# Quantization's last pass and the layer norm's root moved to GpSimd, token units moved out of the norm stage

## The diff under test

- The last pass of each unit's quantization (times the block scale) goes from VectorE to GpSimd (`rescale`), which puts bf16 grid values times scale into the output buffer. VectorE's last rounding pass now writes bf16 into the square's buffer, and a third scale buffer is added.
- In the norm stage GpSimd computes the reciprocal root as a power; ScalarE's root, its table, and VectorE's reciprocal go. Weights are cast by GpSimd's DMA and not by copies; there are five token buffers and not three. TensorE's norm matmul comes after the next projection and not before it.
- No token unit is quantized in the norm stage. The attention has 12 token units (before: 4), the feed-forward 4 (before: 8, and 4 were in the norm stage). GpSimd normalizes them (`load_normal`).
- In the feed-forward, a unit's rounding follows directly in the same turn, not after the next unit. The first queries' transposed load is issued before the down weights' units.

```diff
-X_NOW = [2, 6, 10, 14]
-X_ATT = [0, 1, 3, 4]
-X_FFN = [5, 7, 8, 9, 11, 12, 13, 15]
+X_ATT = [0, 1, 2, 3, 4, 5, 6, 7, 8, 9, 10, 11]
+X_FFN = {1: 12, 3: 13, 5: 14, 7: 15}
...
# SyncE
             def load(k):
-                e.wait_ge(s_qo, k - 2)
+                if k >= 3:
+                    e.wait_ge(s_q, k - 2)
                 e.dma_start(out=win[k % 3][:, 0:UNITS[k][3]], in_=unit_rows(k)).then_inc(d_win[k % 3], 16)
             def put(k):
-                e.wait_ge(s_qo, k + 1)
+                e.wait_ge(s_f, k + 1)
...
-            for k in range(KA, KF):
+            for k in range(KF):
                 if k == UNIT_OF[("g", 0, 0)]:
                     e.wait_ge(s_main, N_MAIN)
                 if k == UNIT_OF[("d", 0, 0)]:
                     e.wait_ge(s_sco, event(VO_AT[3]) + 1)
+                    load_xqT(0)
                 put(k)
                 if k + 3 < KF:
                     load(k + 3)
-            load_xqT(0)
...
# GpSimd
+            def rescale(k):
+                F = UNITS[k][3]
+                NB = F // 16
+                dst, done, before = out_of(k)
+                e.wait_ge(s_q, k + 1)
+                if before:
+                    e.wait_ge(done, before)
+                e.tensor_tensor(out=dst[:, 0:F].rearrange("p (b w) -> p b w", w=16),
+                                in0=Mb[k % 2][:, 0:F].rearrange("p (b w) -> p b w", w=16),
+                                in1=scl[k % 3][:, 0:NB].unsqueeze(2).broadcast_to([128, NB, 16]),
+                                op=ALU.mult).then_inc(s_f, 1)
...
+                e.wait_ge(s_mv, p + 1)
+                e.tensor_scalar(out=sd[:, c], in0=mv[:, c, 1], scalar1=1e-5, scalar2=1.0, op0=ALU.add,
+                                op1=ALU.mult).then_inc(s_sd, 1)
+                e.tensor_scalar(out=nmr[:, c], in0=mv[:, c, 0], scalar1=-1.0, scalar2=1.0, op0=ALU.mult,
+                                op1=ALU.mult).then_inc(s_nm, 1)
+                e.wait_ge(s_sd, p + 1)
+                e.tensor_tensor(out=rstd[:, c], in0=sd[:, c], in1=powr[:, 0:2], op=ALU.pow).then_inc(s_rs, 1)
...
+                if p in (1, 2, 4, 5):
+                    j = (1, 2, 4, 5).index(p)
+                    e.dma_start(out=Wq_b[j][:, :, :], in_=Wq_view[:, 4 * j:4 * j + 4, :]).then_inc(d_wqj[j], 16)
...
+            def load_normal(k):
+                t = UNITS[k][1]
+                e.wait_ge(d_win[k % 3], 16 * (loads_before(k) + 1))
+                e.tensor_scalar(out=win[k % 3][:, :], in0=win[k % 3][:, :], scalar1=nmr[:, t:t + 1],
+                                scalar2=rstd[:, t:t + 1], op0=ALU.add, op1=ALU.mult).then_inc(s_xn, 1)
...
                     square(k)
+                    if k > 0:
+                        rescale(k - 1)
+                    if UNITS[k + 2][0] == "x":
+                        load_normal(k + 2)
...
# VectorE, attention
-                    to_grid(k)
-                    if k > KA:
-                        from_grid(k - 1)
+                    block_max(k)
+                    inverted = block_inverse(k, block_scale(k))
+                    if k > 0:
+                        round_off(k - 1, round_up(k - 1))
+                    to_unit(k, inverted)
...
# VectorE, feed-forward
-                to_grid(k)
-                if k > KF:
-                    from_grid(k - 1)
+                block_max(k)
+                to_unit(k, block_inverse(k, block_scale(k)))
                 if kind == "h" and g0 == 0 and t >= 2:
                     add(t - 2)
-            from_grid(NU - 1)
+                round_off(k, round_up(k))
```

More of the change, by code:

```diff
@@ L31 @@
 VO_AT = [3, 4, 5, 6]
-X_NOW = [2, 6, 10, 14]
-X_ATT = [0, 1, 3, 4]
-X_FFN = [5, 7, 8, 9, 11, 12, 13, 15]
-UNITS = [("x", t, 0, D) for t in X_NOW]
-KA = len(UNITS)
-UNITS += [("x", t, 0, D) for t in X_ATT]
+X_ATT = [0, 1, 2, 3, 4, 5, 6, 7, 8, 9, 10, 11]
+X_FFN = {1: 12, 3: 13, 5: 14, 7: 15}
+UNITS = [("x", t, 0, D) for t in X_ATT]
 UNITS += [("g", i, 0, D) for i in range(22)] + [("u", i, 0, D) for i in range(22)]
@@ L49 @@
     UNITS += [("h", _t, c0, cl) for c0, cl in HGR]
-    if _t < len(X_FFN):
+    if _t in X_FFN:
         UNITS.append(("x", X_FFN[_t], 0, D))
@@ L56, in att_units, with tokens_upto @@
 def att_units(it):
-    n = KF - KA
-    return range(KA + n * it // 16, KA + n * (it + 1) // 16)
+    return range(KF * it // 16, KF * (it + 1) // 16)
 def loads_before(k):
-    return sum(1 for m in range(k % 3, k, 3) if m >= KA and UNITS[m][0] != "h")
+    return sum(1 for m in range(k % 3, k, 3) if UNITS[m][0] != "h")
+def tokens_upto(k):
+    return sum(1 for m in range(k + 1) if UNITS[m][0] == "x")
 def queries_after(ci):
@@ L120, in build_program @@
     xnT = at("xnT", [128, KC, TB], BF16, R0)
-    xr = [at(f"xr{i}", [128, 2, D], F32, R0 + 65536 + 8192 * i) for i in range(3)]
     R1 = R0 + 90112
+    xr = [at(f"xr{i}", [128, 2, D], F32, R0 + 65536 + 8192 * i if i < 3 else R1 + 8192 * (i - 3)) for i in range(5)]
     WdT = at("WdT", [128, 22, D], BF16, R1)
-    Wq_f = [at(f"Wq_f{i}", [128, 4, D], F32, R1 + 16384 * i) for i in range(2)]
     WoB = at("WoB", [128, 16, D], BF16, R1)
@@ L136, in build_program @@
     qT = at("qT", [128, 4, TC], BF16, R3)
-    Wku_f = at("Wku_f", [128, 16, LR], F32, R3 + 8192)
-    Wkv_f = at("Wkv_f", [128, KC, 128], F32, R3 + 12288)
     Wvo = at("Wvo", [128, 4, D], BF16, R3 + 16384)
-    Wq_b = at("Wq_b", [128, 4, D], BF16, R3 + 16384)
     R4 = R3 + 26624
+    Wq_b = [at(f"Wq_b{i}", [128, 4, D], BF16, (R1 + 16384, R1 + 24576, R3 + 16384, R4)[i]) for i in range(4)]
     win = [at(f"win{i}", [128, D], F32, R4 + 4096 * i) for i in range(3)]
@@ L168, in build_program @@
     R5 = R4 + 32768
-    eps = at("eps", [128, 1], F32, R5)
+    sixth = at("sixth", [128, 1], F32, R5 + 1472)
+    powr = at("powr", [128, 4], F32, R5 + 1504)
     negB = at("negB", [128, 8], F32, R5 + 32)
@@ L173, in build_program @@
     bm = at("bm", [128, 64], F32, R5 + 320)
-    scl = [at(f"scl{i}", [128, 64], F32, R5 + 576 + 256 * i) for i in range(2)]
+    scl = [at(f"scl{i}", [128, 64], F32, (R5 + 576, R5 + 832, R2 + 16384)[i]) for i in range(3)]
     rcp = at("rcp", [128, 64], F32, R5 + 1088)
@@ L184, in build_program @@
     d_const, d_wkv, d_wku, d_wvu = [sem(n) for n in ("d_const", "d_wkv", "d_wku", "d_wvu")]
-    d_x = sems("d_x", 3)
+    d_x = sems("d_x", 5)
     d_latn = sems("d_latn", 8)
-    d_wqj = sems("d_wqj", 2)
+    d_wqj = sems("d_wqj", 4)
     d_woj = sems("d_woj", 4)
@@ L195, in build_program @@
     d_st = sems("d_st", 2)
[L196 to L199, removed]
+    s_prep, s_con, s_mv, s_sd, s_nm, s_rs, s_apply, s_tr, s_trev = [
+        sem(n) for n in ("prep", "con", "mv", "sd", "nm", "rs", "apply", "tr", "trev")]
+    s_main, s_mainev, s_wab, s_wabev, s_sq, s_nrm, s_nmax = [
+        sem(n) for n in ("main", "mainev", "wab", "wabev", "sq", "nrm", "nmax")]
     s_b2, s_bs, s_diag, s_bb, s_negb = [sem(n) for n in ("b2", "bs", "diag", "bb", "negb")]
     s_sco, s_exp, s_av, s_ev, s_rec, s_ctx = [sem(n) for n in ("sco", "exp", "av", "ev", "rec", "ctx")]
-    s_dv, s_w, s_mp, s_ma, s_qo = [sem(n) for n in ("dv", "w", "mp", "ma", "qo")]
+    s_dv, s_w, s_mp, s_ma, s_q, s_f, s_xn = [sem(n) for n in ("dv", "w", "mp", "ma", "q", "f", "xn")]
     s_gu, s_sil, s_h, s_dn, s_out = [sem(n) for n in ("gu", "sil", "h", "dn", "out")]
@@ L231, in load_x @@
             def load_x(p):
[L232 to L240, removed]
+                if p >= 5:
+                    e.wait_ge(s_apply, 2 * (p - 4))
+                e.dma_start(out=xr[p % 5][:, :, :], in_=xr_view[:, p, :, :]).then_inc(d_x[p % 5], 16)
             def load(k):
-                e.wait_ge(s_qo, k - 2)
+                if k >= 3:
+                    e.wait_ge(s_q, k - 2)
                 e.dma_start(out=win[k % 3][:, 0:UNITS[k][3]], in_=unit_rows(k)).then_inc(d_win[k % 3], 16)
@@ L274, in _ @@
             e.dma_start(out=const[:], in_=constD).then_inc(d_const, 16)
[L275 to L281, removed]
-                load_x(p)
[L283 to L293, removed]
+            for p in range(16):
+                load_x(p)
+                if p >= 9 and p % 2 == 1:
+                    lat_transpose((p - 9) // 2)
+            for c in range(4, 8):
                 lat_transpose(c)
-            for k in range(KA, KA + 3):
+            e.wait_ge(s_wab, 4)
+            for k in range(3):
                 load(k)
-            for k in range(KA, KF):
+            for k in range(KF):
                 if k == UNIT_OF[("g", 0, 0)]:
@@ L335, in _ @@
                         e.wait_ge(s_tr, t - 3)
[L336 to L348, removed]
+                    e.tensor_scalar(out=xnb[t % 4][:, :], in0=xr[p % 5][:, a, :], scalar1=nmr[:, t:t + 1],
+                                    scalar2=rstd[:, t:t + 1], op0=ALU.add, op1=ALU.mult).then_inc(s_apply, 1)
+                if p == 0:
+                    e.dma_start(out=Wku_b[:], in_=Wku.rearrange("(c p) l -> p c l", p=128)).then_inc(d_wku, 16)
+                if p in (1, 2, 4, 5):
```

(107 more changed lines are left out.)

66 lines of the change are left out of this document (24 added, 42 removed).

## The program it belongs to

```python
def fp4(x):                                   # blocks of 16 along the last axis
    scale = max(max|x_block| / 6, 1e-12)
    q = GRID[searchsorted(MID, |x/scale|)] * sign(x)     # 0 .5 1 1.5 2 3 4 6
    return q * scale

xn = layernorm(x)                             # [4, 4096, 1024], no weights
q = xn @ Wq.T; lat = xn @ Wkv_down.T          # 8 heads of 256, latent 64
k = lat @ Wk_up.T; v = lat @ Wv_up.T
B, T = 4, 2048                                # attention as given by the inputs' shapes
att = softmax(q @ k.T / 16) @ v @ Wo.T
h = silu(fp4(xn) @ fp4(w_gate).T) * (fp4(xn) @ fp4(w_up).T)   # inner size 2816
out = x + att + fp4(h) @ fp4(w_down).T
```

## Where the time went without the edit

| what | us |
|---|---|
| median of 3 runs (lowest, highest) | 1346.91 (1346.16, 1355.27) |
| the profiled execution's own time | 1346.25 |
| span of the profiled execution, slowest core | 1344.7 |
| spans of the 8 cores | 1337.2 to 1344.7 |
| busy: TensorE / VectorE / ScalarE / GpSimd | 1016.9 / 1063.2 / 699.1 / 284.0 |
| first context matmuls in the chain of waits | 195.0 |
| VectorE busy in 400 to 600 us (attention) | 182.9 of 200 |
| ScalarE busy in 400 to 600 us | 171.0 of 200 |
| TensorE busy in 900 to 1345 us (feed-forward) | 406.1 of 445 |
| VectorE busy in 900 to 1345 us | 353.0 of 445 |
| one unit's scale and one unit's inverse on VectorE, 64 blocks | 0.498 and 0.553 |
| GpSimd's casts of weights in the norm stage, together | 20.3 |
| moved in the first four of 40 slices, GB/s | 230, 224, 163, 146 |

### Its profile

One profiled execution on the slowest core, in us unless ns is written; L12 is line 12 of the kernel. 1 busy time (PEld: TensorE's weight loads), 2 busy tenths in 40 slices (PEclk: granted clock), 3 DMA queues, 4 the chain that ended last, 5 costly groups with the idle time before them and its releaser, 6 DMA issues.

```text
span 1344.7 us, 18840 instructions; the slowest of 8 cores (1337.2 to 1344.7 us)
## 1 busy us (share of the span) xinstructions
PE 1016.9 (76%) x6074; PEld 431.3 (32%) x6074; DVE 1063.2 (79%) x1252; ACT 699.1 (52%) x776; POOL 284.0 (21%) x279
## 2 busy tenths in 40 slices
PE   1356667688686767687776747999999999999993
PEld 0123222222222222222222213444444444444441
DVE  4765328989989898989989858999999977777771
ACT  1344459889797979799797922222222212221120
POOL 2354212233333333333333330000000000000000
PEclk9777979999898989999898969999999999999997
DMA  8654283343433334443433322233333222232211
GB/s 230 224 163 146 67 151 104 94 108 97 95 103 102 103 103 103 111 105 104 99 92 94 97 67 72 58 85 84 85 84 85 85 64 61 69 83 77 69 53 45
DMA packets 171552, 131.81 MB, mean 98 GB/s; under 512 B 144704, under 2 KB 145856, under 8 KB 171456
## 3 DMA queue, kind: packets, MB, share of 16 engines
q1 hardware_dynamic: 159088, 104.97, 29.4%
q0 software_dynamic: 12368, 25.63, 7.1%
HBM read 88.76 MB, written 12.71 MB: 75 GB/s over the span
## 4 chain that ended last, share of the span: by engine, by line
PE 34%; DVE 32%; issue 19%; ACT 8%; DMA 2%; POOL 1%; SPq 1%; DVEq 1%; ACTq 0%; POOLq 0%
PE psC L538 7%; DVE win L725 7%; DVE win L727 7%; PE psC L587 6%; DVE bm L704 6%; PE psS L567 6%; PE psS L570 6%; ACT P L674 6%; DVE rcp L710 3%; PE psS L509 3%; PE psS L453 3%; DVE scl L707 3%; DVE win L841 2%; PE psC L580 1%; DMA xr<-x_tok 1%
## 5 line engine op out<-in xcount | busy, mean ns | idle before, releaser
L674 ACT ACTIVATE P<-psS,negB 128x1024 bf16<-128x1024 f32 x512 | 517.7, 1160 | 67.0 <-PE psS L511 66.8
L538 PE MATMUL psC<-P,latN 128*64 128x512 bf16 x2048 | 282.1, 395 | 148.1 <-ACT P L674 86.1
L687 ACT ACTIVATE gs<-psS 128x512 f32<-128x512 f32 x96 | 53.8, 562 | 332.7 <-PE psS L570 290.9
L388 POOL TENSOR_TENSOR Mb<-win 128x1024 bf16<-128x1024 f32 (+1 forms) x72 | 133.5, 1854 | 411.1 <-DVE wqo L732 384.7
L538 PEld LDWEIGHTS psC<-P,latN 128*64 128x64 bf16 x2048 | 115.5, 111 | 315.1 <-issue 277.2
L567 PE MATMUL psS<-WgT,xqT 128*128 128x512 bf16 (+1 forms) x768 | 172.4, 369 | 44.6 <-DVE win L841 27.5
L570 PE MATMUL psS<-WuT,xqT 128*128 128x512 bf16 (+1 forms) x768 | 171.4, 367 | 0.0
L725 DVE SCALAR_TENSOR_TENSOR win<-Mb,win 128x1024 f32<-128x1024 bf16 (+1 forms) x132 | 155.3, 1177 | 17.7 <-ACT Mb L641 17.3
L727 DVE SCALAR_TENSOR_TENSOR win<-Mb,win 128x1024 f32<-128x1024 bf16 (+1 forms) x132 | 155.3, 1177 | 14.8 <-DVE win L725 1.4
L712 DVE SCALAR_TENSOR_TENSOR win<-win,rcp 128x1024 f32<-128x1024 f32 (+1 forms) x132 | 155.7, 1179 | 13.8
L509 PE MATMUL psS<-qT,latT 64*128 64x512 bf16 x512 | 155.6, 384 | 9.3 <-ACT P L674 7.0
(11 more groups left out here) (77 smaller groups left out, 726.1 us busy)
## 6 DMA issues: line engine op xcount, KB each, us to landing
xr<-x_tok SPq DMA_DIRECT2D x16, 1024.0 KB, 6.9
win<-Wg SPq DMA_DIRECT2D x22, 512.0 KB, 3.9
win<-Wu SPq DMA_DIRECT2D x22, 512.0 KB, 3.9
Wq_f<-Wq SPq DMA_DIRECT2D x4, 2048.0 KB, 16.7
win<-Wd SPq DMA_DIRECT2D x16, 512.0 KB, 4.0
xo<-x_tok POOLq DMA_DIRECT2D x16, 512.0 KB, 3.7
o_out<-xo POOLq DMA_DIRECT2D x16, 512.0 KB, 2.9
win<-x_tok SPq DMA_DIRECT2D x12, 512.0 KB, 4.2
```

The lines of the kernel that those rows point to most:

```text
L538: mm = e.matmul(psC[a * 64:(a + 1) * 64, n * 512:(n + 1) * 512], latN[:, w0:w0 + 64], P[(2 * g + a) % 4][:, c * 512:(c + 1) * 512], start= ...
L674: e.activation(out=P[(2 * g + a) % 4][:, :], in_=psS[ev % 3][:, :], func=AF.Exp, bias=negB[:, h:h + 1], scale=SCALE).then_inc(s_exp, 1)
```

## Measured

The edit cost 1.0% of the run time.

The changed kernel took 1362.55 us (median), the kernel before 1347.12 us on the same chip: ratio 1.0103, 95% interval 1.0081 to 1.0126. It is slower by 1%, and the interval leaves out 1. The profiled execution took 1359.69 us, its slowest core's span is 1358.2 us (before: 1344.7).

A forecast was written before the change was run, and what follows sets the result against it. Loads of tokens and Wq were to limit the norm stage, a two-unit chain through GpSimd the attention, and TensorE was over 90% busy in the feed-forward. 1347 - 50 + 15 - 17 - 5 = 1290, stated as 1285 us; range 1230 to 1325.

The forecast's parts named there:

- -50 for the norm stage: Norm stage: waits for ScalarE's root, token units and casts go; stage ends near 145 us, not 195: -50 us.
- +15 for the attention: Attention: 10 x 9.5 + 70 x 7.6 = 627 us, counted as +15 us with evictions.
- -22 for the feed-forward and its start: Feed-forward: -17 us from the first queries' early transpose, -5 us from less VectorE work.
- the price of 7.6 us per unit: Attention: squaring, rescaling, load and VectorE's work form a chain of about 15.2 us over two units, 7.6 per unit.
- the 605 us of the attention before: Attention of the kernel before, taken to run from 195 to about 800 us, with 72 units in 605 us.
- 9.5 each for the first ten units: Attention: for the first ten or so token units GpSimd also waits for the load before the next squaring, about 9.5 us each.
- If the loads keep ahead: Attention, faster case: loads keep ahead and the kernel takes about 1235 us; no chance of its own given.
- A rescaling of 3 us on GpSimd: Attention, slower case: 8.2 us per unit, some 70 us longer, about 1355 us; slower by over 1% had chance 0.04.
- a tail of 20 us: Norm stage: after the limiting load of tokens and Wq, about 109 us, a tail of some 20 us ends the stage.
- -17 for the first queries' wait: Feed-forward: the early transpose of the first queries takes away a 17.1 us wait, counted as -17 us.
- -5 for the rest: Feed-forward: four token units fewer and one pass less help VectorE, but units wait for ScalarE's square: -5 us.

The follow-up runs named there:

- both orders changed: Changed kernel with the load of unit k+3 issued before the store of k, and k-1 rescaled before k is squared, in the attention: 1298.67 us, ratio 0.9643.

## Review

### Why the prediction was wrong

The forecast was 1285 us (1230 to 1325), faster with a chance of 0.88; measured were 1362.55 us, 1% slower than the 1347.12 before. Its sum was -50 for the norm stage, +15 for the attention, -22 for the feed-forward and its start. Measured: -36.7, +74.8, -24.6. So the step that failed is the attention, 60 of the 70 us that the three terms together missed: the price of 7.6 us per unit was too low, the 605 us of the attention before, from which the +15 was counted, was too long, and a hold between VectorE and GpSimd (second point below) had no term at all.

**Main cause of the outcome.** The attention grew from 585.9 to 660.7 us because it got 80 units for 72 while a unit still took 8.2 us (8.14 before, 8.26 after), though VectorE had lost a pass of 1.2 us. The moved pass is to blame for the pace: with it back on VectorE in the attention alone the kernel took 1321.8 us, 2% less than before the change (ratio 0.9799, 0.977 to 0.9828). Two things made the pass dearer on GpSimd than on VectorE.

- First, a round trip. On GpSimd the rescaling (the moved pass) of a unit stands behind the next unit's squaring, SyncE issues the store behind the rescaling, and the next load behind the store; two units share that trip, 15.8 us on the chain of waits. With nothing changed but the load issued ahead of the store in the attention, the kernel took 1305.0 us, 57.5 us less, and a unit 7.60 us.
- Second, a hold between VectorE and GpSimd. Where a VectorE pass reading two SBUF tensors met GpSimd's multiply, the later one waited: the first rounding pass took 2.15 us with the load early and the rescaling on GpSimd, 1.17 us with the rescaling on VectorE. Where loads were hardly waited for any more, taking the pass (1.26 us) and the wait ahead of it (0.17) off VectorE should have made a unit 1.43 us shorter; it made it 0.26 us shorter, 7.60 against 7.86. This agrees with what the Trainium skill says in "SBUF — State Buffer", section "Who interferes with whom": a VectorE instruction with two SBUF inputs and a GpSimd instruction that reads SBUF exclude each other for a whole instruction, whichever issued first, and a VectorE instruction with one input, outside its two-port modes, isn't affected. The trace agrees on the last point too: the block maximum (1.21 us) and the reciprocal (0.55) kept their times beside GpSimd's work. The kernel before had shown the hold already: its scale, which reads one SBUF tensor, took 0.86 us beside a squaring and ended 0.06 us after it, with means of 0.68 us in the attention and 0.20 in the feed-forward, where GpSimd computes nothing. Whether that is the two-port case which the Trainium skill sets apart, no run here shows.

**The round trip: right mechanism, too short.** The prediction saw that squaring, rescaling and load would set the pace, at 15.2 us for two units or 7.6 per unit, and 9.5 each for the first ten units, whose loads GpSimd must normalize: 627 us in all. The attention took 660.7, 34 more. From the tenth unit's rescaling to the last one's a unit took 8.02 us, 29 us more than 7.6 over 70 units. From the stage's start to the tenth unit's rescaling it took 110 us and not 95; seven of them on the chain, from 188.93 to 258.01 us, took 9.87 each. (TensorE ended the stage 11 us before the last rescaling.) In the trip itself the prediction did not name the 1.22 us that SyncE spends on issuing the transposing store before the load behind it, and it priced the scale at 0.5 us where it took 1.01 in the mean of the attention, since it met GpSimd's square there.

**The base of the attention.** The prediction took the attention before as about 605 us, from 195 to "about 800". The last context matmul of the kernel before starts at 780.8 us, and the attention was 585.9 us. So the "627 us, +15" was +41 by its own estimate of 627: this alone is 26 of the 60 us that the attention's term missed, and without the slip the forecast would have been near 1311. That lies inside its own range, so the slip alone doesn't explain the miss.

**The rivals of the prediction.** If the loads keep ahead, it said, about 1235 us. With the load issued early they did keep ahead, and the kernel took 1305: the hold took back most of what VectorE had shed, and the norm stage was 13 us short of its forecast as well. A rescaling of 3 us on GpSimd was to give 8.2 us per unit and about 1355 us. The rescaling took 1.92 us, so that this came near the outcome is luck; nor do its own figures give it, since 0.6 us more on 80 units is 48 us and not 70.

**Eight more units.** Their cost was not set apart. With four token units in the attention as before the change, and twelve in the feed-forward, the kernel took 1311.8 us: the attention was 70 us shorter and the feed-forward 21.5 us longer. In the norm stage four units had been part of a stage that gained only 36.7 us by all of its changes, and what they alone had cost there was not tried; in the attention, where the units set the pace, each cost 8 to 10 us.

**Norm stage.** The wait for ScalarE's root went, and GpSimd's idle time before its normalizing fell from 81.8 to 59.8 us, of which 57.5 is now for TensorE. TensorE stood still for 35.0 us, to 74 us, until Wq's casting load landed (the four took 50.5 us from issue, median), while the token loads, five pairs in flight, landed 16.0 us after theirs (6.9 before): the sum had counted the bytes and not their order. So the load did not limit the stage to its end, with a tail of 20 us, as the prediction had it: from 75 to 160 us TensorE was busy for 67 of 85 us and the DMA engines for 0.31 of the time. That an earlier issue would give back the missing 13 us was not tried.

**Feed-forward.** Forecast were -17 for the first queries' wait and -5 for the rest; measured are -24.6 in all, right in sum by luck. The wait of 17.1 us at the stage's start did go: the first gate matmul followed the last context matmul within 0.3 us. But a new wait of 12.0 us came at the second token tile, whose queries are loaded only behind GpSimd's last divisions, so the two together gave 5 us. The other 19.5 us came with less VectorE work, 364 us in the last 538 against 446 in the last 564 before; how they divide between the four units fewer, the moved pass and the new order was not tried. Eight more units cost 21.5 us here, so four fewer may be worth about 11 (an estimate from that run).

### What to carry to other kernels

Before a pass is moved off the busiest engine, follow what its end releases: here a buffer was free when the rounding ended, but the load into it stood in SyncE's queue behind a store that waited for the moved pass, and exchanging two issues was worth 57.5 us. Price a moved pass by what runs beside it on both engines: of 1.43 us per unit taken off VectorE 0.26 remained, since VectorE and GpSimd held each other up; the Trainium skill warns in "Perfetto Trace Analysis", section "Optimizing Scalar/DVE Operations", that moving work between these two might not help. Here it gave 0.26 of 1.43 us per unit at best, and as made it cost 1%. And take the price of a short pass from the stage where it will run: the scale's mean of 0.50 us hid 0.20 without GpSimd and 0.68 beside it. Count a stage's units times the pace per unit, between marks that the trace gives, before work is moved into that stage from one that doesn't bind.

### What the runs showed that was not expected

- The hold doesn't stretch a pass in proportion; the times are those of a later pass that starts when the earlier one ends. A 1.16 us rounding pass that met the 1.92 us rescaling took 2.32 us and ended 1.08 us after it; a scale of 64 values per partition took 0.88 us, ending 0.09 us after the square (0.26 us in the feed-forward of the changed kernel).
- Who came first decides who pays. With the rescaling begun 0.30 us into VectorE's pass it took 2.70 us and VectorE its usual 1.22; with both orders changed, which puts it there throughout, the rescaling's mean went from 1.92 to 2.64 us, and VectorE lost the time as a wait for the square instead (70.0 us in 165 to 750 us).
- More work on VectorE made the kernel faster: with one pass (1.26 us in its wide form) put back on it for each of 80 units the kernel took 1321.8 us, 40.8 less than the change as made.
